# Experts' weights written to DRAM as BF16 beside the attention, and read from there by the last stage

**Profile.** How to read it: one execution, slowest core, us unless ns; L and a number is a source line. 1 busy time by engine, 2 the same in 40 slices (tenths; PEclk the granted TensorE clock), 3 DMA queues, 4 the chain that set the end, 5 groups by cost and what they waited for, 6 DMA issues and landing times.

```text
span 1550.1 us, 31813 instructions; the slowest of 8 cores (1497.6 to 1550.1 us)
## 1 busy us (share of the span) xinstructions
PE 1389.4 (90%) x11909; PEld 748.1 (48%) x12001; DVE 588.8 (38%) x1018; ACT 863.1 (56%) x796; POOL 373.7 (24%) x337
## 2 busy tenths in 40 slices
PE   3479999999999999998999999999999899999753
PEld 3333333333333333332333676776767585967453
DVE  5645776543223233333322133222323232323254
ACT  4656777778777778776774243333424252523254
POOL 6650000010000000004000224243333333341554
PEclk9769999999999999999999999999999999999855
DMA  9577877899920245323093499999999999994400
GB/s 200 162 144 143 177 149 158 163 165 177 209 84 1 70 76 73 45 39 55 11 174 101 104 170 157 173 149 174 152 185 140 182 142 174 158 149 71 58 2 2
DMA packets 152659, 190.64 MB, mean 123 GB/s; under 512 B 27701, under 2 KB 121909, under 8 KB 150464
## 3 DMA queue, kind: packets, MB, share of 16 engines
q0 software_dynamic: 85632, 123.61, 51.3%
q1 hardware_dynamic: 66880, 65.02, 15.5%
HBM read 270.04 MB, written 158.33 MB: 276 GB/s over the span
## 4 chain that ended last, share of the span: by engine, by line
PE 76%; DVE 7%; issue 5%; DMA 4%; ACT 4%; SPq 2%; POOL 1%; another core or an unknown queue 1%; DVEq 0%; POOLq 0%; ACTq 0%
PE p_f L1689 18%; PE p_sc L1849 15%; PE p_f L1747 10%; PE p_f L1878 6%; PE p_sc L1764 5%; PE p_pv L1778 5%; PE p_sm L1849 3%; PE p_pv L1849 3%; DMA out<-y,idxG 3%; PE p_sm L1782 3%; PE p_f L1800 2%; ACT Pt L1470 2%; PE p_pv L1878 2%; PE p_sm L1878 2%; DVE hT L1396 1%
## 5 line engine op out<-in xcount | busy, mean ns | idle before, releaser
L1470 ACT ACTIVATE Pt<-p_sc,bias 128x2048 bf16<-128x2048 f32 x256 | 504.1, 1969 | 172.8 <-PE p_sc L1764 167.2
L1689 PE MATMUL p_f<-xnT,gring 128*128 128x512 bf16 x1408 | 338.7, 384 | 7.0 <-DVE A L1272 4.1
L1689 PEld LDWEIGHTS p_f<-xnT,gring 128*128 128x128 bf16 x1408 | 124.6, 98 | 175.6 <-issue 52.3
L659 POOL DMA_INDIRECT out<-y,idxG x80 | 125.3, 1567 | 221.8 <-ACT y L1509 150.8
L1396 DVE TENSOR_TENSOR hT<-sg,p_sc 128x512 bf16<-128x512 bf16 x152 | 104.5, 688 | 191.9 <-PE p_sc L1849 135.0
L1747 PE MATMUL p_f<-Dw,hS 128*128 128x512 bf16 x704 | 166.2, 380 | 0.0
L1849 PE MATMUL p_sc<-xT,wG 128*128 128x0 bf16 x1216 | 138.6, 251 | 19.5 <-issue 11.3
L485 POOL DMA_DIRECT2D gring<-sw_gate x22 | 19.5, 886 | 562.5 <-PE p_f L1689 386.3
L1498 ACT ACTIVATE sg<-p_sc 128x512 bf16<-128x512 f32 x152 | 90.0, 597 | 105.8 <-PE p_sc L1849 59.9
L1878 PE MATMUL p_f<-wD,hT 128*128 128x0 bf16 x616 | 112.9, 335 | 38.9 <-DVE hT L1396 30.4
L1849 PE MATMUL p_sc<-xT,wU 128*128 128x0 bf16 x1216 | 139.0, 251 | 6.6 <-issue 6.6
(11 more groups left out here) (277 smaller groups left out, 1574.2 us busy)
## 6 DMA issues: line engine op xcount, KB each, us to landing
wG<-w_gate POOLq DMA_DIRECT2D x8, 2816.0 KB
wU<-w_up POOLq DMA_DIRECT2D x8, 2816.0 KB
wD<-w_down POOLq DMA_DIRECT2D x8, 2816.0 KB
gring<-sw_gate POOLq DMA_DIRECT2D x22, 512.0 KB, 8.7
gring<-sw_up POOLq DMA_DIRECT2D x22, 512.0 KB, 10.7
kept_g<-zeros SPq DMA_DIRECT2D x4, 2816.0 KB, 13.1
kept_u<-zeros SPq DMA_DIRECT2D x4, 2816.0 KB, 14.9
kept_d<-zeros SPq DMA_DIRECT2D x4, 2816.0 KB, 36.0
```

The lines of the kernel that those rows point to most:

```text
L659: g.indirect_dma_start(out_h[:, :], bass.IndirectOffsetOnAxis(ap=idxG[:, n:n + 1].bitcast(U32), axis=0), y[a % YN][:, :], None, bounds_che ...
L1470: s.activation(Pt[st % 2][:, :], p_sc[:, :], AF.Exp, scale=0.125, bias=bias[:, st // 64:st // 64 + 1]).then_inc(act_done, 1)
L1689: mm = t.matmul(p_f[m][:, :], gring[k % 3][:, w0:w0 + 128], xnT[:, kc * T + tg * 512: kc * T + tg * 512 + 512], start=(kc == 0), stop=(kc ...
```

**Old kernel.**

- median of the runs: 1551.85 us (1547.96 to 1690.84, 3 runs)
- profiled execution: 1551.82 us, span of its slowest core (3) 1550.1 us
- spans of the cores: 0 to 3: 1534.2, 1542.4, 1534.3, 1550.1; 4 to 7: 1508.4, 1501.7, 1497.6, 1515.7 us
- granted TensorE clock, mean: 0.944 on cores 0 to 3, 0.954 on 4 to 7 (medians)
- TensorE matmul busy: 1389.4 us, 90%
- ScalarE, VectorE, GpSimd busy: 863.1, 588.8, 373.7 us
- software DMA queue: 123.61 MB, 51.3% of the 16 engines' span
- hardware DMA queue: 65.02 MB, 15.5%
- HBM read and written: 270.04 and 158.33 MB, 276 GB/s

**Computes.**

```python
xn = _layernorm(x, axis=-1)                       # x: 8 x 2048 x 1024, f32
# attention: q, k, v through 32 harmonics, 16 heads of 64, softmax over 2048 keys
scores = jax.nn.softmax(xn @ gate_w.T, axis=-1)   # 8 experts
topk_w, topk_i = jax.lax.top_k(scores, 2)
topk_w = topk_w / (topk_w.sum(-1, keepdims=True) + 1e-20) * 2.5
combine = zeros((T, 8)).at[arange(T)[:, None], topk_i].set(topk_w)
g = silu(einsum('td,edf->etf', xn, w_gate)) * einsum('td,edf->etf', xn, w_up)   # f = 1408
expert_out = einsum('etf,efd->etd', g, w_down)
y = einsum('te,etd->td', combine, expert_out)
shared = silu(xn @ sw_gate) * (xn @ sw_up) @ sw_down                            # 2816 wide
```

**Modification.**

`kept`, its zeros, the writes to it and the waits on them are gone. In their place 24 DRAM to DRAM DMAs (three for each expert, 2816 KB of BF16 written from 5632 KB of f32) are issued by GpSimd at fixed steps of the attention, seven from step 6 and seventeen from step 92, nine steps apart, in one sorted order with the loads of the shared expert's groups, the load of `Dw` and the first unit's gathers. The eight experts' units load BF16 from `half` with plain DMAs, and the four last units read the same tensors by index. The first unit's gathers are issued three steps apart from step 191 and no longer together. The lines that only drop names and semaphores are left out.

```diff
@@ -46,6 +46,11 @@
 PX_STEP = 14
 OH_STEP = (31, 43, 53, 60)
 PIECES = 4
+DW_STEP = 72
+CAST_STEP = tuple(6 + 9 * j for j in range(7)) + tuple(92 + 9 * j for j in range(17))
 
 
 RQ_STEP = {1: 3, 2: 21, 3: 37}
@@ -181,7 +186,8 @@
     out_h = nc.dram_tensor("out", [T, D], F32, kind="ExternalOutput")
     xn_h = nc.dram_tensor("xn", [T, D], BF16, kind="Internal")
 
-    kept = [nc.dram_tensor(f"kept_{n}", [OV * 128, NC8 * FE], BF16, kind="Internal") for n in "gud"]
+    half = [nc.dram_tensor(f"half_{n}", [E * 128, NC8 * FE], BF16, kind="Internal") for n in "gud"]
 
     base = (nc.sbuf_base + 31) // 32 * 32
 
@@ -443,14 +445,6 @@
                             ).then_inc(xn_sent[j % 4], 16)
             for i in range(2):
                 e.dma_start(xo[i][:, :], x_h[i * 128:(i + 1) * 128, :]).then_inc(xo_in[i], 16)
-            e.wait_ge(vec_done, M["vec", "const"])
-            for n, h in enumerate(kept):
-                for q in range(OV):
-
-                    e.wait_ge(pe_done, M["pe", "sc", 8 * (n * OV + q)])
-                    e.dma_start(h[q * 128:(q + 1) * 128, :].rearrange("p (c j) -> p c j", j=352),
-                                bass.AP(zeros, 0, [[352, 128], [0, NC8 * FE // 352], [1, 352]])
-                                ).then_inc(kept_clear, 16)
             for i in range(NT):
                 b = i % 2
                 e.wait_ge(vec_done, M["vec", "evac", ("D", i, 1, 2)])
@@ -544,13 +538,60 @@
                 g.iota(tile, pat, base=first, channel_multiplier=mult,
                        allow_small_or_imprecise_dtypes=True).then_inc(pool_done, 1)
 
-            for k in range(3, 2 * NGRP):
-
-                kk = k - 3
-                half, c = kk // NGRP, (kk % NGRP) * 2 + 1
-                g.wait_ge(pe_done, M["pe", "item", ("U", c, 2 * half + 1)])
-                load_group(k)
-                if k == 10:
+            def gather(u, t):
+                a = tile0(u) + t
+                if a >= XN:
+                    g.wait_ge(pe_done, M["pe", "xT", a - XN])
+                g.indirect_dma_start(
+                    xg[:, (a % XN) * D:(a % XN + 1) * D], None, xn_h[:, :],
+                    bass.IndirectOffsetOnAxis(ap=idxG[:, a:a + 1].bitcast(U32), axis=0),
+                    bounds_check=last_row, oob_is_err=False).then_inc(xg_in[a % XN], 16)
+            def gathers(u):
+                for t in range(tiles_of(u)):
+                    gather(u, t)
+            def clear_rows():
+                g.wait_ge(pe_done, M["pe", "sc", 191])
+                C.up("xg_clear")
+                g.memset(xg[:, :], 0.0).then_inc(pool_done, 1)
+                g.wait_ge(pool_done, M["pool", "xg_clear"])
+                for b in range(4):
+                    g.wait_ge(xn_sent[b], 16 * NT // 4)
+            def write_half(j):
+                e_, m = j // 3, j % 3
+                if m < 2:
+                    w = (w_gate_h, w_up_h)[m][e_].rearrange("(p c) f -> p (c f)", c=NC8)
+                    to = half[m][e_ * 128:(e_ + 1) * 128, :]
+                else:
+                    w = w_down_h[e_].rearrange("(c p) d -> p c d", p=128)
+                    to = half[2][e_ * 128:(e_ + 1) * 128, :].rearrange("p (c d) -> p c d", c=NFM)
+                g.dma_start(to, w).then_inc(half_in[e_], 16)
+            step_of = {it: s for s, it in flat}
+            def freed_by(k):
+                half_, c = (k - 3) // NGRP, ((k - 3) % NGRP) * 2 + 1
+                return ("U", c, 2 * half_ + 1)
+            loads = [(step_of[freed_by(k)], 0, k) for k in range(3, 2 * NGRP)]
+            loads += [(s, 1, j) for j, s in enumerate(CAST_STEP)] + [(DW_STEP, 2, 0)]
+            loads += [(191 + 3 * t, 3, t) for t in range(tiles_of(0))]
+            for s, kind, k in sorted(loads):
+                if kind == 0:
+                    g.wait_ge(pe_done, M["pe", "item", freed_by(k)])
+                    load_group(k)
+                elif kind == 1:
+                    g.wait_ge(pe_done, M["pe", "sc", s])
+                    write_half(k)
+                elif kind == 3:
+                    if k == 0:
+                        clear_rows()
+                    g.wait_ge(pe_done, M["pe", "sc", s])
+                    gather(0, k)
+                else:
                     g.wait_ge(vec_done, M["vec", "tables"])
                     g.wait_ge(vec_done, M["vec", "evac", ("MB", NTG - 1)])
                     g.wait_ge(pe_done, M["pe", "item", ("OH", len(OH_STEP) - 1)])
@@ -563,61 +604,27 @@
             def load_gu(u):
                 b = u % 2
                 if u < E:
-                    for w, h in ((wG, w_gate_h), (wU, w_up_h)):
-                        g.dma_start(w[b][:, :], h[u].rearrange("(p c) f -> p (c f)", c=NC8)
+                    g.wait_ge(half_in[u], 48)
+                    for w, h in ((wG, half[0]), (wU, half[1])):
+                        g.dma_start(w[b][:, :], h[u * 128:(u + 1) * 128, :]
                                     ).then_inc(wgu_in[b], 16)
                 else:
-                    for w, h in ((wG, kept[0]), (wU, kept[1])):
+                    for w, h in ((wG, half[0]), (wU, half[1])):
                         g.indirect_dma_start(
                             w[b][:, :], None, h[:, :],
                             bass.IndirectOffsetOnAxis(ap=idxWG[:, u - E:u - E + 1].bitcast(U32),
                                                       axis=0),
-                            bounds_check=last_kept, oob_is_err=False).then_inc(wgu_in[b], 16)
+                            bounds_check=last_half, oob_is_err=False).then_inc(wgu_in[b], 16)
 
             def load_d(u):
                 if u < E:
-                    g.dma_start(wD[:, :].rearrange("p (c d) -> p c d", c=NFM),
-                                w_down_h[u].rearrange("(c p) d -> p c d", p=128)
-                                ).then_inc(wd_in, 16)
+                    g.dma_start(wD[:, :], half[2][u * 128:(u + 1) * 128, :]).then_inc(wd_in, 16)
                 else:
                     g.indirect_dma_start(
-                        wD[:, :], None, kept[2][:, :],
+                        wD[:, :], None, half[2][:, :],
                         bass.IndirectOffsetOnAxis(ap=idxWG[:, u - E:u - E + 1].bitcast(U32),
                                                   axis=0),
-                        bounds_check=last_kept, oob_is_err=False).then_inc(wd_in, 16)
-
-            def keep(u):
-
-                b = u % 2
-                where = bass.IndirectOffsetOnAxis(ap=idxO[:, u:u + 1].bitcast(U32), axis=0)
-                g.wait_ge(wgu_in[b], 32 * (u // 2 + 1))
-                g.wait_ge(kept_clear, 16 * 3 * OV)
-                for w, h in ((wG, kept[0]), (wU, kept[1])):
-                    g.indirect_dma_start(h[:, :], where, w[b][:, :], None,
-                                         bounds_check=last_kept, oob_is_err=False
-                                         ).then_inc(gu_kept[b], 16)
-                g.wait_ge(wd_in, 16 * (u + 1))
-                g.indirect_dma_start(kept[2][:, :], where, wD[:, :], None,
-                                     bounds_check=last_kept, oob_is_err=False).then_inc(d_kept, 16)
-
-            def gathers(u):
-                for t in range(tiles_of(u)):
-                    a = tile0(u) + t
-                    if a >= XN:
-                        g.wait_ge(pe_done, M["pe", "xT", a - XN])
-                    g.indirect_dma_start(
-                        xg[:, (a % XN) * D:(a % XN + 1) * D], None, xn_h[:, :],
-                        bass.IndirectOffsetOnAxis(ap=idxG[:, a:a + 1].bitcast(U32), axis=0),
-                        bounds_check=last_row, oob_is_err=False).then_inc(xg_in[a % XN], 16)
-
-
-            g.wait_ge(pe_done, M["pe", "sc", 191])
-            C.up("xg_clear")
-            g.memset(xg[:, :], 0.0).then_inc(pool_done, 1)
-            g.wait_ge(pool_done, M["pool", "xg_clear"])
-            for b in range(4):
-                g.wait_ge(xn_sent[b], 16 * NT // 4)
-            gathers(0)
+                        bounds_check=last_half, oob_is_err=False).then_inc(wd_in, 16)
 
             g.wait_ge(pe_done, M["pe", "item", ("U", NFS - 1, 3)])
             load_gu(0)
@@ -626,24 +633,13 @@
             for u in range(NUNIT):
                 if u:
                     g.wait_ge(pe_done, M["pe", "down", u - 1])
-                    if u < E + 1:
-                        g.wait_ge(d_kept, 16 * u)
                 load_d(u)
                 if u + 1 < NUNIT:
                     if u:
                         g.wait_ge(pe_done, M["pe", "gu", u - 1])
-                        if u < E + 1:
-                            g.wait_ge(gu_kept[(u - 1) % 2], 32 * ((u - 1) // 2 + 1))
-                    if u == E - 1:
-
-                        keep(u)
-                        g.wait_ge(gu_kept[0], 32 * E // 2)
-                        g.wait_ge(gu_kept[1], 32 * E // 2)
                     load_gu(u + 1)
                 if u + 2 < NUNIT:
                     gathers(u + 2)
```

(48 more changed lines are left out.)

**Estimate beforehand.** The prediction took TensorE to bound both stages touched. From 1552 us it took 8 for the output's buffers and 3 for a late gather, and added 3 for the attention's backlog: 1544 us, range 1522 to 1592.

**Effect.** Run time went up by 7.8%.

The kernel takes 1672.36 us (median of 4 runs, 1669.84 to 1672.9) against 1551.85 us before (median of 1547.96, 1551.85 and 1554.38; a fourth run of 1690.84 us, in a slow state of the chip that each kernel meets now and then, is left out): a ratio of 1.0777, with an interval of 1.0746 to 1.0807. The change makes it slower by 120 us. In the profiled execution the slowest core is core 6, with a span of 1670.8 us.

What follows compares the result with a forecast made beforehand.

Steps and rivals of the forecast that it cites:

- The price of a copy: In the attention, one written matrix of 2.88 MB takes an estimated 18 us of all DMA engines, at 161 GB/s.
- The backlog: In the attention near 700 us, some 15 us of delayed DMA work may form and drain afterwards, costing 3 us.
- The ring of three buffers: Shared expert's groups in the attention: used up every 21.7 us, asked for two ahead, so some 40 us delay is borne.
- The last stage: The experts' units after the attention: they give back about 10 us, while the last four units stay as they are.
- the output's buffers: In an expert's unit, TensorE's 8.1 us wait for y, held up by the output's adds, should go; counted as 8 us.
- a late gather: At the seventh to eighth unit, GpSimd stands 18 us behind the kept copies, delaying the next gathers; removal gives 3 us.
- The wait for the last product of a unit: In an expert's unit, TensorE's longest wait, on VectorE, 30.4 us in twelve pieces; the change leaves it alone.
- The way to the other side: Attention copies take 25 us or more, overfill 730 us, groups fall behind; about 1600 us, 0.24 for slower by over 2%.

**Why the prediction was wrong.**

**The main cause.** The 24 copies ask for more of the DMA engines than the attention has left, so TensorE waits 138 us for weights and residual tiles behind them. The engines are full from about 120 to 960 us, and the first expert starts 151 to 164 us later than before. What makes a copy so dear is its read of 5.77 MB of f32 from DRAM, beside the 2.88 MB that it writes there. With the source of seventeen of the 24 copies in SBUF, and the same bytes cast and written, the kernel took 1538.9 instead of 1672.4 us; with the same seventeen reading half as many bytes from DRAM, as BF16 and without a cast, it took 1563.8 us. From 360 us to the first expert, the software queue took 391 us of all engines with the source in SBUF and 401 us with BF16, against 616 us with f32 from DRAM.

The windows from 80 us to the first expert's gate, each on the slowest core, show the sum (duration, busy time and instructions of TensorE, its weight loads, VectorE, ScalarE and GpSimd, then granted clock, DMA share, GB/s). In this order they are of the kernel before, of the kernel with only twelve of the 24 copies (the other experts' weights loaded from f32 in the last stage, as before), of the kernel with eighteen, and of the kernel after with its 24:

```profile
80.00:881.00 801.00, 766.59 (x5610) 274.63 (x5599) 331.40 (x613) 571.25 (x369) 77.00 (x84) 0.98 0.57 110
```

```profile
80.00:871.00 791.00, 761.45 (x5571) 272.14 (x5573) 329.62 (x604) 568.89 (x367) 84.44 (x95) 0.99 0.72 112
```

```profile
80.00:918.00 838.00, 771.60 (x5573) 274.66 (x5575) 328.98 (x600) 568.00 (x366) 88.25 (x100) 0.96 0.91 126
```

```profile
80.00:1027.00 947.00, 783.09 (x5533) 274.62 (x5532) 326.33 (x596) 566.52 (x362) 89.04 (x103) 0.92 1.00 129
```

Share times duration is the engines' time: 457 us (the zeros written to `kept` included), 570, 763 and 947 us. While it is well below the 800 us that TensorE needs, the copies cost nothing: with twelve the first expert starts at 867.7 us in the mean of the cores, before at 872.5 us, and the kernel takes 1527.7 us. At 763 us the first waits appear: with eighteen it starts at 915.1 us, and the kernel takes 1564.2 us; with 24 copies the attention is as long as its DMA. From twelve to 24 copies it grows by 377 us, 31 us for each copy. That is more than the 17 to 27 us read for a copy below; that the groups' loads get dearer beside the copies would explain it, but was not measured by itself.

**The price of a copy: the step that failed.** The prediction took 18 us of all engines for a copy, from the last stage of the kernel before, where 161 GB/s were written at a share of 0.98. A copy alone in a quiet stretch did take 17.4 us, in the kernel with twelve. In the kernel after it took 26.5 us, between 480 and 600 us. In the stage that the rate was taken from, the weights go to SBUF, so that DRAM carries two bytes for each one written; the copies make it three. The price does not follow these bytes alone: in quiet stretches a copy of 2.88 MB took 17.4 us from f32 in DRAM, 13.6 us from f32 in SBUF and 10.8 us from BF16 in DRAM. What the runs show is that it goes up by half in a full stretch for the first kind. At 26.5 us, one every 26 us is the whole of the engines by itself, and nothing is left for the groups.

An estimate of what DRAM carries in that stretch, with all of the software queue's bytes counted as copies', is 3 x 11.91 + 3.14 = 38.9 MB in 120 us, 324 GB/s for each core, with all eight at it; in the last stage before, 5.77 x 3 MB in 73 us are 237 GB/s for the weights alone. The Trainium skill, HBM Reference, "Specifications (TRN2)", gives about 358 GB/s as what a core gets when both cores of a pair stream, and says that a core by itself measures above that. The 324 GB/s lie below its figure, and the quiet copy, 8.65 MB in 19.5 us or 444 GB/s, lies above it. That it is the neighbour's traffic which makes the copies dearer would fit this, but no run had one core of a pair copy alone, so why the price rises stays open.

**The backlog.** The prediction expected a demand of about 1.0 of the engines, with a backlog of 15 us that drains again. A demand that is already put at 1.0 has no room for an error in its one large term. The ring of three buffers for the shared expert's groups was said to bear a delay of 40 us, and the groups came to land after 40.8 and 44.3 us in the median. The reasoning about the ring was right, and the number that went into it was not.

**The residual tiles: a path that was left out.** Only the groups were looked at. But VectorE needs a residual tile for each output tile, and that tile is loaded after a store of the same buffer has landed. The wait for this was 78.9 us of the 138. One store, after which the next load of the same buffer could go, took 59 us, from 478 to 538 us:

```profile
477.96 0.34 SPq L451 DMA_DIRECT2D out<-xo  x1
537.75 0.33 SPq L455 DMA_DIRECT2D xo<-x  x1
```

Both lie on the hardware queue, and its packets of 4,096 bytes, sixteen for each engine, stand beside the copies' packets of 22,528 bytes. Those last an estimated 3.4 us each, worked out from this view of core 6 from 572 to 588 us; sixteen turns behind one of them would be 54 us.

```profile
q0 software_dynamic: 77, 1.73, 101.3%
```

With gate and up copied in rows an eighth as long, the worst landing was 26 us and these waits 11.5 us, while the waits for the groups rose from 47.4 to 111.0 us, and the time only fell from 1672.4 to 1649.7 us. The Trainium skill, DMA: Bandwidth & Descriptors, "Queues, rings and completion order", says that each engine takes its queues in turn, a packet at a time. The worst landing, 59 us beside long packets and 26 us beside short ones, agrees with it; the median, 13.4 and 12.7 us, hardly shows it.

**The clock.** Each long wait also lowered the granted clock: 0.57 from 600 to 640 us, where TensorE worked for 8.66 of 40 us, and 0.92 over the attention instead of 0.98, with TensorE busy for 783 us there instead of 767. This was not in the sum. It is why the first expert starts 164 us later on core 6 with waits of 138 us, at least in part.

**The last stage: right in kind, too small on the core in view.** The prediction gave it 10 us: 8 for the output's buffers and 3 for a late gather. The eight experts' units, which the prediction priced on core 3, together became 28.5 us shorter there and 10 us shorter on core 6, with the share of the DMA engines down from 0.98 in a unit to 0.63. The wait for the last product of a unit, which was said to stay, shrank as well, from 30.4 us on core 3 to 18.4, while the 8.1 us for the output's buffers, which were to go, only fell to 5.4. In the mean of the eight cores the stretch from the first expert's gate to the end shrank by 20 us (650.5 to 630.8), while that gate itself came 154 us later (872.5 to 1026.6).

**The way to the other side.** The prediction did name what happened: copies that read f32 and write BF16 in the same DRAM take 25 us or more, and the groups fall behind. It gave it 24 chances in 100, and about 1600 us; the copies did take 26.5 us, and the residual tiles and the clock, which it left out, came on top.

**What to carry to other kernels.**

Price a DRAM to DRAM copy from a row that shows one under the same load, and count what it reads from DRAM beside what it writes; the rate of a load into SBUF gave 18 us where the copy took 26.5. And when the stage's demand then comes near 1.0, count on waits, since the price itself rises when the copies never pause (17.4 to 26.5 us here). A copy put "beside" a stage is free only up to that stage's room: twelve of the 24 cost nothing, eighteen delayed the first expert by 43 us, and 24 by 154 us, for a gain of 20 us behind it. List every transfer that the stage waits for, also those on another queue: here a store that had landed after 2.7 us took 59.

**What the hardware showed that was not expected.**

The same DMA of 2.88 MB written took 17.4 us of all engines in a quiet stretch and 26.5 us in a full one. A store of 512 KB that had landed after 2.7 us in the median took 59 us behind packets of 22,528 bytes. A copy of 2.88 MB from BF16 to BF16 within DRAM, which needs no cast, took 10.8 us of the engines in a quiet stretch, 0.717 of 15 us, as this view shows (last seventeen copies from BF16, core 7, 499 to 514 us):

```profile
q0 software_dynamic: 80, 2.88, 71.7%
```

With f32 in SBUF as the source it took 13.6 us, 0.970 of 14 us, although DRAM then carries half as many bytes (last seventeen copies from SBUF, core 5, 494 to 508 us):

```profile
q0 software_dynamic: 143, 2.88, 97.0%
```

And the four empty units at the end took 86 to 90 us on cores 0 to 3 and 71 us on cores 4 to 7 in the profile of before, and 70 to 71 and 87 to 92 us the other way round in the profile of after. The change is not needed for that: in later runs of the kernel before, cores 4 to 7 were the longer ones too (1533.6 to 1551.7 us in one, against 1499.5 to 1521.3 us). What sets it stays open.
